# A fused transformer kernel: another way for the scales of the last weights, another place for the last residual

## The edit

The scales of the weights go to DRAM straight from the tile in which they stand, in two transfers that turn them on the way: one number on each partition becomes one number of a DRAM row, so that an 11 x 128 and a 4 x 128 block are written in pieces of 4 bytes. The first waits for the scales of w1n, the second for those of w2n and their inverses, which are two new columns. Each has its own broadcast load. The transposition on TensorE and the copy on ScalarE go. At the end, GpSimd multiplies the residual by the inverse scales of w2n's rows (wrel), ScalarE multiplies it by the inverse scale of the hidden values (wy), and two float32 matmuls with the identity put it into DN_PS ahead of the 12 others, in place of one matmul of zeros; the multiplication into o4 then gives the output, and the two additions go.

```diff
@@ -190,11 +190,10 @@
         sw_max = sb("sw_max", [P, QROWS, 2])
         sw_top = sb("sw_top", [P, QROWS])
         sw_inv = sb("sw_inv", [P, QROWS])
-        sw = sb("sw", [P, QROWS])
-        isw = sb("isw", [P, QROWS])
-        sw_rows = sb("sw_rows", [QROWS, P])
-        sw_b = sb("sw_b", [P, QROWS * P])
-        sw_dram = nc.dram_tensor("sw_dram", [QROWS, P], F32).ap()
+        sw = sb("sw", [P, QROWS + KD])
+        isw = sb("isw", [P, R1])
+        sw_b = sb("sw_b", [P, (QROWS + KD) * P])
+        sw_dram = nc.dram_tensor("sw_dram", [QROWS + KD, P], F32).ap()
 
 
         keys = sb("keys", [P, S])
@@ -420,14 +419,27 @@
             sp.dma_start(w2n[:], w2).then_inc(w2_in, 16)
 
 
-            sp.wait_ge(sw_copied, 1)
-            sp.dma_start(sw_dram, sw_rows[:]).then_inc(sw_out, 16)
-            sp.wait_ge(sw_out, 16)
-            sp.dma_start(sw_b[:], sw_dram.rearrange("r p -> (r p)").partition_broadcast(P)).then_inc(sw_in, 16)
-
-            for half in y_ready:
-                sp.wait_ge(half, 1)
-            sp.dma_start(out, xres[:]).then_inc(out_done, 16)
+            SCALE_ROWS = [slice(0, R1), slice(R1, QROWS + KD)]
+
+            def scales_out(i):
+                rows = SCALE_ROWS[i]
+                sp.dma_start(sw_dram[rows, :].rearrange("r p -> p r"), sw[:, rows], allow_slow_non_contiguous=True).then_inc(sw_out[i], 16)
+
+            def scales_in(i):
+                rows = SCALE_ROWS[i]
+                sp.wait_ge(sw_out[i], 16)
+                sp.dma_start(sw_b[:, rows.start * P:rows.stop * P],
+                             sw_dram[rows, :].rearrange("r p -> (r p)").partition_broadcast(P)).then_inc(sw_in[i], 16)
+
+            sp.wait_ge(sw_ready[0], 1)
+            scales_out(0)
+            sp.wait_ge(isw_low_ready, 1)
+            scales_out(1)
+            scales_in(0)
+            scales_in(1)
+
+            sp.wait_ge(y_ready, KD)
+            sp.dma_start(out, o4[:]).then_inc(out_done, 16)
             sp.wait_ge(out_done, 16)
 
         @block.gpsimd
@@ -499,7 +511,7 @@
             inverse_deviation()
             pool.wait_ge(isw_low_ready, 1)
             for c in range(KD):
-                nc.gpsimd.tensor_scalar(w2n[:, c, :], w2n[:, c, :], isw[:, R1 + c:R1 + c + 1], MAGIC,
+                nc.gpsimd.tensor_scalar(w2n[:, c, :], w2n[:, c, :], sw[:, QROWS + c:QROWS + c + 1], MAGIC,
                                         ALU.mult, ALU.add).then_inc(w_scaled_pool, 1)
             for b in range(B - 1):
                 pool.wait_ge(rsum_ready, b + 1)
@@ -511,15 +523,15 @@
             nc.gpsimd.tensor_tensor(floor4[:], veps4[:, 0:1], half[:, 1:2], ALU.pow).then_inc(floor4_ready, 1)
             inverse_deviation()
 
+            pool.wait_ge(x4_copied, 1)
+            pool.wait_ge(sw_in[1], 16)
+            nc.gpsimd.tensor_tensor(wrel[:], xres[:], sw_b[:, QROWS * P:], ALU.mult).then_inc(x4_divided, 1)
+
             pool.wait_ge(silu4_done, 1)
             pool.wait_ge(up4_read, 1)
             nc.gpsimd.tensor_tensor(h4[:, 0:HALF4], th[:, 0:HALF4], us[:, 0:HALF4], ALU.mult).then_inc(h4_ready, 1)
             pool.wait_ge(half_top, 1)
             nc.gpsimd.tensor_scalar(sh[:, 2:3], sh[:, 0:1], 1.0 / QMAX, QEPS, ALU.mult, ALU.max).then_inc(half_guarded, 1)
-
-            pool.wait_ge(x4_copied, 1)
-            pool.wait_ge(o4_ready, 1)
-            nc.gpsimd.tensor_tensor(xres[:, 0:P], xres[:, 0:P], o4[:, 0:P], ALU.add).then_inc(y_ready[0], 1)
 
         @block.vector
         def _(dve):
@@ -666,8 +678,8 @@
             statistics(3, ACC)
             centred(3, ACC).then_inc(xn3_ready, 1)
             dve.wait_ge(vstep, n[0])
-            link(nc.vector.tensor_scalar(sw[:, R1:], sw_max[:, R1:, 0], 1.0 / QMAX, QEPS, ALU.mult, ALU.max))
-            nc.vector.reciprocal(isw[:, R1:], sw[:, R1:]).then_inc(isw_low_ready, 1)
+            link(nc.vector.tensor_scalar(sw[:, R1:QROWS], sw_max[:, R1:, 0], 1.0 / QMAX, QEPS, ALU.mult, ALU.max))
+            nc.vector.reciprocal(sw[:, QROWS:], sw[:, R1:QROWS]).then_inc(isw_low_ready, 1)
             dve.wait_ge(rstd_ready, 4)
             dve.wait_ge(keys_copied, 1)
             nc.vector.tensor_scalar(keys[:], keys[:], rstd[:, 3:4], None, ALU.mult).then_inc(keys_scaled, 1)
@@ -730,7 +742,7 @@
             dve.wait_ge(xq_turned, KD)
             nc.vector.tensor_scalar(xqt[:, 1, :], XQT_PS[1], -MAGIC, None, ALU.add).then_inc(xq_copied[1], 1)
 
-            dve.wait_ge(sw_in, 16)
+            dve.wait_ge(sw_in[0], 16)
             for hf in range(2):
                 cols = slice(hf * HALF4, (hf + 1) * HALF4)
                 for src, done, o, dst, read in ((GATE4, gate4_done, 0, gs, gate4_read), (UP4, up4_done, I4, us, up4_read)):
@@ -749,7 +761,8 @@
             dve.wait_ge(half_guarded, 1)
             link(nc.vector.scalar_tensor_tensor(out=sh[:, 3:4], in0=sh[:, 1:2], scalar=1.0 / QMAX, in1=sh[:, 2:3],
                                                 op0=ALU.mult, op1=ALU.max))
-            link(nc.vector.reciprocal(sh[:, 4:5], sh[:, 3:4]))
+            nc.vector.reciprocal(sh[:, 4:5], sh[:, 3:4]).then_inc(sh_inverted, 1)
+            dve.wait_ge(sh_inverted, 1)
 
             for part in range(HPARTS):
                 cols = slice(part * 2 * P, min((part + 1) * 2 * P, I4))
@@ -757,15 +770,13 @@
             dve.wait_ge(hm_turned, HPARTS)
             nc.vector.tensor_scalar(hqt[:, 4:6, :], HMT_PS[2][:, 0:2 * P].rearrange("p (c q) -> p c q", q=P),
                                     -MAGIC, None, ALU.add).then_inc(hq_copied[1], 1)
+            dve.wait_ge(sw_in[1], 16)
             for c in range(KD):
                 cols = slice(c * P, (c + 1) * P)
                 dve.wait_ge(dn_done, c + 1)
                 nc.vector.scalar_tensor_tensor(out=o4[:, cols], in0=DN_PS[c], scalar=sh[:, 3:4],
                                                in1=sw_b[:, 2 * I4 + c * P:2 * I4 + (c + 1) * P],
-                                               op0=ALU.mult, op1=ALU.mult).then_inc(o4_ready, 1)
-            dve.wait_ge(x4_copied, 1)
-            dve.wait_ge(o4_ready, KD)
-            nc.vector.tensor_tensor(xres[:, P:], xres[:, P:], o4[:, P:], ALU.add).then_inc(y_ready[1], 1)
+                                               op0=ALU.mult, op1=ALU.mult).then_inc(y_ready, 1)
 
         @block.scalar
         def _(act):
@@ -871,8 +882,6 @@
                 turned_weights(i)
             act.wait_ge(xn3_ready, 1)
             nc.scalar.copy(xres[:], ACC).then_inc(x3_copied, 1)
-            act.wait_ge(sw_turned, 1)
-            nc.scalar.copy(sw_rows[:], SWT_PS).then_inc(sw_copied, 1)
 
             def exponential(b):
                 for q in range(ST):
@@ -904,6 +913,9 @@
                 cols = slice(hf * HALF4, (hf + 1) * HALF4)
                 act.wait_ge(gate4_read, hf + 1)
                 nc.scalar.activation(th[:, cols], gs[:, cols], ACT.Silu).then_inc(silu4_done, 1)
+            act.wait_ge(x4_divided, 1)
+            act.wait_ge(sh_inverted, 1)
+            nc.scalar.activation(wy[:], wrel[:], ACT.Copy, scale=sh[:, 4:5]).then_inc(xw_ready, 1)
             for part in range(2):
                 act.wait_ge(hm_turned, part + 1)
                 nc.scalar.activation(hqt[:, 2 * part:2 * part + 2, :], HMT_PS[part][:, 0:2 * P].rearrange("p (c q) -> p c q", q=P),
@@ -1106,10 +1118,6 @@
             pe.wait_ge(keys_scaled, 1)
             for q in range(ST):
                 pe.wait_ge(wq_copied, 3 + q)
-                if q:
-                    pe.wait_ge(sw_ready[0], 1)
-                    pe.wait_ge(isw_low_ready, 1)
-                    nc.tensor.transpose(SWT_PS, sw[:], ident).then_inc(sw_turned, 1)
                 for b in range(B):
                     rows = slice(b * R, (b + 1) * R)
                     last = mm(SCORES[b][q], xn[rows, q * P:(q + 1) * P], keys[rows, :], start=True, stop=True)
@@ -1132,7 +1140,6 @@
             pe.wait_ge(wq_copied, EARLY_TURNS)
             pe.wait_ge(x3_copied, 1)
             warm(WARM_SCORES, 0)
-            pe.wait_ge(sw_copied, 1)
             for b in range(B - 1):
                 if b == 1:
                     mm(PV_PS, ident, xres[:], start=True, stop=False)
@@ -1177,7 +1184,9 @@
                     c = 2 * part + i
                     last = nc.tensor.transpose(HMT_PS[part][:, i * P:(i + 1) * P], hm[:, c * P:(c + 1) * P], ident)
                 last.then_inc(hm_turned, 1)
-            warm(1, 0)
+            pe.wait_ge(xw_ready, 1)
+            for n in range(KD):
+                mm(DN_PS[n], ident, wy[:, n * P:(n + 1) * P], start=True, stop=False)
             for c in range(C4):
                 if c < 4:
                     pe.wait_ge(hq_copied[0], c // 2 + 1)
@@ -1185,7 +1194,7 @@
                     pe.wait_ge(hq_copied[1], 1)
                 rows = min(P, I4 - c * P)
                 for n in range(KD):
-                    last = mm(DN_PS[n], hqt[0:rows, c, :], w2q[0:rows, c, n * P:(n + 1) * P], start=c == 0, stop=c == C4 - 1)
```

(16 more changed lines are left out.)

## What the kernel has to compute

```python
x = x + _L1_xattn_ref(_layernorm(x), ctx_2048, ctx_2048, gamma)     # the third stage
x = x + _L1_ffn_ref(_layernorm(x), w_gate_up, w_down)               # the last stage

def _quant_dequant(v, axis):
    scale = max(max(abs(v), axis) / 127, 1e-8)
    return clip(round(v / scale), -127, 127) * scale

def _L1_ffn_ref(x, w_gate_up, w_down):          # w_gate_up 1408 x 256, w_down 256 x 704
    xq, w1q = _quant_dequant(x, -1), _quant_dequant(w_gate_up, -1)
    gate, up = split(xq @ w1q.T)
    hq = _quant_dequant(silu(gate) * up, -1)
    return hq @ _quant_dequant(w_down, -1).T
```

## Where the time went without the edit

| | us |
|---|---|
| time, median of 3 runs (81.92 to 88.06) | 82.14 |
| time of the profiled execution | 82.15 |
| its span, from the first to the last instruction, slowest core (0) | 80.4 |
| spans of the eight cores | 79.1 to 80.4 |
| busy: TensorE, VectorE, ScalarE, GpSimd | 71.1, 42.8, 45.5, 47.5 |
| granted TensorE clock, mean of each core | 1.000 |

### Profiler output for the unedited kernel

How to read it: one execution, slowest core, us unless ns; L and a number is a source line. 1 busy time by engine, 2 the same in 40 slices (tenths; PEclk the granted TensorE clock), 3 DMA queues, 4 the chain that set the end, 5 groups by cost and what they waited for, 6 DMA issues and landing times.

```text
span 80.4 us, 1400 instructions; the slowest of 8 cores (79.1 to 80.4 us)
## 1 busy us (share of the span) xinstructions
PE 71.1 (88%) x460; PEld 54.4 (68%) x460; DVE 42.8 (53%) x127; ACT 45.5 (57%) x103; POOL 47.5 (59%) x66
## 2 busy tenths in 40 slices
PE   3959999999799899999999999999695969899830
PEld 1245978975398899999999989867542648254520
DVE  1150006636643657253433197997748857679650
ACT  6102047564399999475752215969849989622300
POOL 5040310999999999999999980038564703313020
PEclk9999999999999999999999999999999999999999
DMA  0969999999999999999999972000000680000001
GB/s 9 154 167 305 289 320 326 297 309 282 326 289 341 324 315 336 286 297 341 308 306 323 313 263 91 6 0 8 0 0 3 228 195 0 0 0 0 0 8 65
DMA packets 5073, 14.95 MB, mean 186 GB/s; under 512 B 573, under 2 KB 1098, under 8 KB 5066
## 3 DMA queue, kind: packets, MB, share of 16 engines
q1 hardware_dynamic: 5066, 14.86, 60.6%
HBM read 14.72 MB, written 0.14 MB: 185 GB/s over the span
## 4 chain that ended last, share of the span: by engine, by line
PE 53%; DVE 17%; POOL 15%; ACT 4%; DMA 4%; issue 3%; DVEq 0%
PE bank L1028 17%; PE bank L1050 11%; POOL up_lo L458 10%; DMA xres<-x_dram 4%; PE bank L1040 4%; PE bank L919 3%; PE bank L1063 3%; PE bank L947 3%; DVE arena L738 3%; ACT arena L880 2%; ACT w1q L783 2%; PE bank L1115 2%; POOL rstd L451 2%; POOL wob L483 1%; DVE arena L701 1%
## 5 line engine op out<-in xcount | busy, mean ns | idle before, releaser
L458 POOL TENSOR_TENSOR up_lo<-up_raw,up_hi 128x704 fp32r<-128x704 f32 (+1 forms) x18 | 30.0, 1712 | 0.0
L919 PE MATMUL bank<-zeros_b 128*128 128x512 bf16 x42 | 13.2, 439 | 1.2 <-DVE zeros_b L542 1.2
L777 ACT CAST up_hi<-up_raw 128x704 fp32r<-128x704 f32 (+1 forms) x18 | 14.0, 788 | 0.0
L1050 PE MATMUL bank<-down_w,hid_t 128*128 128x256 f32 x50 | 13.7, 384 | 0.0
L1028 PE MATMUL bank<-up_hi,xt_hi 128*128 128x352 f32 (+1 forms) x36 | 11.0, 388 | 0.6 <-POOL up_lo L458 0.4
L860 ACT ACTIVATE sg<-bank,rstd 128x176 f32<-128x176 f32 x18 | 7.3, 412 | 6.9 <-PE bank L1028 6.9
L625 DVE COPY hid_t<-bank 128x128 f32<-128x128 f32 (+1 forms) x18 | 6.1, 339 | 8.8 <-PE bank L1040 8.7
L1050 PEld LDWEIGHTS bank<-down_w,hid_t 128*128 128x128 f32 x50 | 8.3, 190 | 0.9 <-DVE hid_t L625 0.2
L1028 PE MATMUL bank<-up_hi,xt_lo 128*128 128x352 f32 (+1 forms) x36 | 8.8, 324 | 0.0
L1028 PE MATMUL bank<-up_lo,xt_hi 128*128 128x352 f32 (+1 forms) x36 | 8.7, 324 | 0.0
L919 PEld LDWEIGHTS bank<-zeros_b 128*128 128x128 bf16 x42 | 4.4, 109 | 5.3 <-issue 1.4
(11 more groups left out here) (177 smaller groups left out, 117.1 us busy)
## 6 DMA issues: line engine op xcount, KB each, us to landing
up_raw<-moe_up_dram SPq DMA_DIRECT2D x17, 352.0 KB, 12.8
down_w<-moe_down_dram SPq DMA_DIRECT2D x5, 640.0 KB, 14.6
arena<-ctx_t_dram SPq DMA_DIRECT2D x2, 512.0 KB, 6.7
sw_b<-sw_dram SPq DMA_DIRECT2D x1, 832.0 KB, 6.0
w1n<-w_dram SPq DMA_DIRECT2D x1, 768.0 KB, 17.1
w2n<-w_dram SPq DMA_DIRECT2D x1, 704.0 KB, 20.1
w1n<-w_dram SPq DMA_DIRECT2D x1, 640.0 KB, 19.0
up_raw<-moe_first_dram SPq DMA_DIRECT2D x1, 368.0 KB, 8.6
```

Of the source, the lines that this page charges most:

```text
L458: nc.gpsimd.tensor_tensor(up_lo[:, k % WBUFS, 0:w], up_raw[:, k % RAWS, 0:w], up_hi[:, k % WBUFS, 0:w].bitcast(F32), ALU.subtract).then_in ...
L777: nc.scalar.copy(up_hi[:, k % WBUFS, 0:w], up_raw[:, k % RAWS, 0:w]).then_inc(w_hi, 1)
L919: mm(bank[b][:], zeros_b[:, 0:P], zeros_b[:], start=True, stop=True)
L1050: last = mm(ACC, hid_t[:, e % HTS, o:o + P], down_w[:, j, :], start=False, stop=j == CH - 1)
```

## Forecast, written ahead of the run

The prediction took a serial chain through all engines from 56 us on to bound the kernel, with no transfer holding it up. Terms of -0.2, -0.5 and +0.4 us summed to -0.3 us, giving 81.85 us, range 81.2 to 82.8 us.

## On the chip

Change in run time: +17.8%.

The changed kernel took 96.38 us (median of 4 runs, 95.74 to 97.05) against 82.03 us for the kernel before. The ratio is 1.178, with a 95% interval of 1.172 to 1.184: slower by 14 us.

The account below looks back on a forecast made before the run.

Parts of the forecast that it names:

- the chain from 56 us on: From 56 us a serial chain through all engines binds the kernel; no transfer holds it up, each piece costs its full length.
- the broadcasts may be issued as late as 64.4 us: Latest broadcast issue before GpSimd's hidden values at 72.0 us: 0.7 us for its residual product, 6.9 us for the broadcast.
- I expect 1,408 pieces of 4 bytes to fit into that: The first turning transfer fits between its scales being ready at 53.6 us and 64.4 us, over 10 us.
- The rival named in the prediction: First turning transfer takes about 13 us, hidden values about 2.3 us late, 84.1 us; slower by over 2% had chance 0.11.
- The transposition of the scales leaves the chain, -0.2 us: Between the halves of the score products, 0.21 us goes; maxima and exponentials move up by as much.
- The last addition goes, -0.5 us: At the end, the residual's addition goes: 0.39 us and some 0.1 us of handing over.
- The product that brings the residual in, +0.4 us: Ahead of the last product, identity products of about 0.6 us replace a matmul of zeros of 0.21 us.
- ScalarE's scaling is ready in time: Before the last product, ScalarE needs about 0.4 us from near 74.7 us; TensorE ends its transpositions only at 76.11 us.

## Review

### Why the prediction was wrong

The main cause of the outcome: 1,920 pieces of 4 bytes are written side by side into one DRAM buffer. Such writes complete very late, and while they are open other transfers and the engines are held up too. A transfer of 1,408 of them, added to the kernel before and read by nobody, was complete only 18.1 us after its issue and made that kernel 7 us slower (88.97 us, ratio 1.085); with the same pieces 64 bytes apart, on another chip, it was complete after 4.2 us and the kernel took 82.1 and 82.2 us, as before. In the changed kernel the first of the two transfers took 18.1 us on the slowest core and the second was complete 22.5 us after the first was issued, so the two broadcasts were issued at 69.6 and 74.0 us, where the one of the kernel before was issued at 60.8 us. With TensorE turning the scales again, and the rest of the change kept, the kernel took 81.60 us.

The prediction was 81.85 us, within 81.2 to 82.8 us, and the time was 96.38 us. Step by step:

- That the chain from 56 us on has no slack for what stands on it, and that no transfer held it up before: right for the kernel before.
- That the broadcasts may be issued as late as 64.4 us, since GpSimd's product of the residual stands ahead of its half of the hidden values: this bound was right in kind. In the changed kernel the second broadcast was issued at 74.0 us, 9.6 us past that bound, and took 10.5 us in place of 6.9 us, which makes 13.2 us; the hidden values were late by 13.4 us. With the pieces turned within SBUF it was issued at 69.3 us and the kernel took 86.5 us.
- "I expect 1,408 pieces of 4 bytes to fit into that", namely into over 10 us: **this is the step that failed.** The prediction gives no reason for it, and no row stood behind it, since the kernel before had no transfer of such pieces. On the slowest core the first transfer took 18.1 us. Its pieces were read and sent quickly: 1,338 packets passed between 50 and 54 us, and none between 58 and 62 us. The completion was what the kernel waited for, and it came at 69.6 us.
- The rival named in the prediction had the right mechanism (the turning transfer is too slow and GpSimd is held by the second broadcast) and too small a size: 13 us for the first transfer and 84.1 us. Three things were missing. The two transfers add up: 18.1 us for the first and 4.4 us more for the second. The second broadcast then took 10.5 us for 256 KB, where the same broadcast took 4.7 us with the pieces turned within SBUF: no bytes moved between 69 and 74 us, though the first was issued at 69.6 us, and after the first had passed, from 78 us on, the second alone moved at 6 to 68 GB/s; why it was so slow the traces don't show. And TensorE, idle ahead of the hidden values, came back at half the granted clock: its six transpositions at the end took 1.51 us in place of 0.84 us. A kernel slower by over 2% was given a chance of 0.11.
- The transposition of the scales leaves the chain, -0.2 us: the direction was right and the size too small. The third exponential starts 2.26 us after the first score product in place of 2.69 us, so 0.4 us, since VectorE's two maxima no longer have a pause between them.
- The last addition goes, -0.5 us: right. In the kernel with only the residual moved, the store is issued 0.63 us after the last multiplication starts, in place of 1.20 us.
- The product that brings the residual in, +0.4 us: too dear. It stands for 0.45 us on that kernel's chain, in place of 0.21 us for the matmul of zeros, so +0.24 us.
- ScalarE's scaling is ready in time: right, 75.06 us against 75.67 us.

The last three together made 0.3 us in the timed runs of the kernel with only the residual moved (ratio 0.9965, interval 0.9917 to 1.0013), which is within the measurement. How the loss divides is known only roughly. With the turning transfers alone and the residual in its old place, two runs took 93.26 and 89.59 us; only VectorE waits for the broadcasts there, and for its first products only for the first. Moving the residual costs nothing by itself but puts the second, later broadcast in front of GpSimd's half of the hidden values. And a part of the loss is no wait for the scales: on the slowest core of the changed kernel VectorE's half of the rounded tokens, which reads none of these scales, started at 76.98 us in place of 69.63 us, after an idle time of 4.3 us that no releaser in the trace explains and a stretch of TensorE at half clock. The prediction had no term for that.

On completion the Trainium skill ("DMA: Bandwidth & Descriptors", section "Anatomy of one DMA — SWDGE (gpsimd) path") says, of transfers issued by GpSimd, that the semaphore can't be updated before the last byte is confirmed in the target memory, that this confirmation makes up most of a fixed cost of about 2 us, and that DRAM as the target is the slowest case. By an estimate with that price both transfers would have fitted with ease. The traces agree with it for whole rows (1.8 us for 128 pieces of 44 bytes) and for 4-byte pieces into SBUF (2.0 us), and differ from it by nine times (18.1 us) for 1,408 4-byte pieces side by side in DRAM; there the measured time decides.

### What to carry to other kernels

A transfer's length is its time to completion, not the time its packets take in the DMA engines; where no row has a transfer of the same kind of pieces and the same target, the estimate should be wide, and the wait behind it should not stand in front of critical work. Don't turn a matrix by writing single numbers side by side to DRAM: here the transposition on TensorE cost 0.4 us of the chain, and the transfers in its place, alone, 7 to 11 us by two runs. When one engine's program order places an unimportant wait ahead of important work, the slack of that wait is part of the price.

### What the runs showed of the hardware

- 1,408 writes of 4 bytes to DRAM were complete after 18.1 us side by side (16.3 us on another core) and, on another chip, after 3.5 to 5.3 us 64 bytes apart; as 128 pieces of 44 bytes the same numbers took 1.5 to 2.0 us. Why neighbours wait the traces don't show. Distances between 4 and 64 bytes, fewer pieces side by side, and one core alone were not tried.
- While such writes are open, a store of 13 rows of 512 bytes from another queue took 12.46 us in place of 1.3 us (8.2 to 12.5 us over the eight cores). On the two cores whose traces have the end of the small writes it was complete 0.2 us after them. The Trainium skill ("DMA: Bandwidth & Descriptors", section "Back-pressure in remote DMA") tells of transfers between cores that stalled writes stall the other queues of the same DMA engine too; the store behaves as if this held for writes to DRAM, which no run here shows by itself.
- In the changed kernel VectorE and ScalarE also had idle times for which every visible releaser had ended, on six of eight cores. On core 1, from its waits (who waited for what: us in total, times, longest):

```profile
...
DVE arena L726 <- remote: 4.3, 1, 4.3
...
```

"Remote" stands where no engine of the trace explains the wait. The longest was 8.9 us (VectorE, core 0). Such idle times of VectorE or ScalarE after 50 us stand in the three kernels that write 4-byte pieces side by side to DRAM, and in none of the kernel before, the one with TensorE turning the scales, the one that turns within SBUF, and the two with the spare transfer apart or as rows. On the slowest core of the changed kernel they were not on the chain. What they wait for stays open. One candidate is the loading of instructions, which uses the DMA engines too: in these three kernels the 16 KB that one queue of instructions begins to load between 52 and 58 us took up to 4.0 us, and over 2 us on 20 of the 24 cores, where it took 0.9 to 1.7 us in the five others. Whether an engine waited for it no run shows. On core 0, from 54 to 56 us, first the changed kernel and then the one before (queue, packets, MB, share of 16 engines in 2 us, so 3.8 us and 0.9 us):

```profile
...
q8 instruction: 1, 0.02, 11.9%
...
```

```profile
...
q8 instruction: 1, 0.02, 2.7%
...
```
